# Graph layer with gated update: bf16 parts for the bias terms and counts, and a picked tile's products in two portions

## The diff under test

Counts and biases become exact sums of bf16 parts. A window's counts are split by ACT into two bf16 parts (one more ACTIVATE a group), and L755's one product becomes two accumulating bf16 products. The bias vectors (folded `b2`, and `bg`, `bt`) are split once by DVE into three bf16 parts each, placed by DMA into rows 64 to 66 and 96 to 98 of a zeroed 128 x 257 bf16 tile `biasw`. `cblk` becomes 128 x 128 bf16: rows 0 and 32 hold the two parts of the clipped count, rows 64 to 66 whether a node has any edge, rows 96 to 98 ones. So three DVE operations build it in place of one, and the bias product moves from `pa` after division by the count into `px`, where it isn't divided. The new `node_bias` runs after `node_x` in slot 3, with `count_rows` put ahead of `pick_sources` on DVE. A picked tile's 75 products are given to PE in two portions: 36 at the old place, and 39 at the start of the next slot's `pre_products`, with `pre_done` only after the second.

```diff
@@ count_use, on ACT, after silu
-                nc.scalar.activation(cnt_use[DE:P, j:j + 1].bitcast(F32R), cnt_win[DE:P, j:j + 1],
-                                     ACT.Copy).then_inc(cnt_kept, 1)
+                nc.scalar.activation(cnt_use[DE:P, j, 0:1], cnt_win[DE:P, j:j + 1], ACT.Copy).then_inc(cnt_half, 1)
+                act.wait_ge(cnt_half, i * NG + (j + 1))
+                nc.scalar.activation(cnt_use[DE:P, j, 1:2], cnt_use[DE:P, j, 0:1], ACT.Identity,
+                                     bias=cnt_win[DE:P, j:j + 1], scale=-1.0).then_inc(cnt_kept, 1)
@@ agg_products
-                nc.tensor.matmul(pagg[j % SUMS][:, WIN:2 * WIN],
-                                 lhsT=cnt_use[DE:P, j:j + 1].bitcast(F32R).to_broadcast([WIN, P]),
-                                 rhs=ident[DE:P, DE:P].bitcast(F32R), start=True, stop=True).then_inc(agg_done, 1)
+                for k in range(2):
+                    mm = nc.tensor.matmul(pagg[j % SUMS][:, WIN:2 * WIN],
+                                          lhsT=cnt_use[DE:P, j, k:k + 1].to_broadcast([WIN, P]),
+                                          rhs=ident16[DE:P, DE:P], start=(k == 0), stop=(k == 1))
+                mm.then_inc(agg_done, 1)
@@ node_x, node_bias
                 if not first(m):
-                    pe.wait_ge(xg_ready, b)
-                nc.tensor.matmul(px[s][:, 0:2 * D], lhsT=xT_blk[s][:, :], rhs=wx[:, :],
+                    pe.wait_ge(gt_ready, b)
+                nc.tensor.matmul(px[s][:, 0:2 * D], lhsT=xT_blk[s][:, :], rhs=wx[:, :], start=True, stop=False)
+
+            def node_bias(b, s, m):
+
+                if isinstance(b, int):
+                    pe.wait_ge(bias_in, 32)
+                pe.wait_ge(cblk_ready, b + 1)
+                nc.tensor.matmul(px[s][:, 0:2 * D], lhsT=cblk[s][:, :], rhs=biasw[:, 0:2 * D], start=False, stop=True)
+                nc.tensor.matmul(px[s][:, 2 * D:2 * D + 1], lhsT=cblk[s][:, :], rhs=biasw[:, 2 * D:2 * D + 1],
                                  start=True, stop=True).then_inc(node_x_mm, 1)
@@ node_agg
-                pe.wait_ge(cblk_ready, b + 1)
...
-                nc.tensor.matmul(pa[s][:, 2 * D:2 * D + 1], lhsT=cblk[s][VR - 1:VR, :], rhs=ones[VR - 1:VR, 0:1],
-                                 start=True, stop=True)
-                nc.tensor.matmul(pa[s][:, 0:2 * D], lhsT=ablk[s][:, :], rhs=w2a[:, :], start=True, stop=False)
-                nc.tensor.matmul(pa[s][:, 0:2 * D], lhsT=cblk[s][:, :], rhs=vec[:, :],
-                                 start=False, stop=True).then_inc(node_mm, 1)
+                nc.tensor.matmul(pa[s][:, 0:2 * D], lhsT=ablk[s][:, :], rhs=w2a[:, :],
+                                 start=True, stop=True).then_inc(node_mm, 1)
@@ pre_products
-                    for b in range(NB):
-                        for k in range(PIECES):
-                            mm = nc.tensor.matmul(pre[j][:, PC * D:(PC + 1) * D], lhsT=pick[q][:, b, :],
...
-                mm.then_inc(pre_done, 1)
+                    picked_rows(j, 0, HALF)
+                else:
+                    mm.then_inc(pre_done, 1)
@@ PE's body
+                    if near(i, j, 1) and (j + 1) % NG in PICKED and not first(near(i, j, 1)[0]):
+                        picked_rows((j + 1) % NG, HALF, NB).then_inc(pre_done, 1)
                     if near(i, j, 2) and not first(near(i, j, 2)[0]):
                         pre_products(*near(i, j, 2))
                     if j == 3 and closed(i) is not None:
                         node_x(*in_turn(closed(i)))
+                        node_bias(*in_turn(closed(i)))
@@ count_rows, on DVE
-                nc.vector.tensor_scalar(cblk[s][:, :], aggcnt[0:VR, 1, bass.ds(b * P, P)], floor[:, 0:1], None,
-                                        ALU.max).then_inc(cblk_ready, 1)
+                blk = bass.ds(b * P, P)
+                nc.vector.tensor_scalar(cblk[s][HI:LO + 1, :], aggcnt[HI:LO + 1, 1, blk], 1.0, None,
+                                        ALU.max).then_inc(cnt_ready, 1)
+                nc.vector.tensor_scalar(cblk[s][SOME:SOME + PIECES, :], aggcnt[SOME:SOME + PIECES, 1, blk], 0.0, None,
+                                        ALU.is_gt).then_inc(cnt_ready, 1)
+                dve.wait_ge(cnt_ready, b * 2 + 2)
+                nc.vector.scalar_tensor_tensor(out=cblk[s][LO:LO + 1, :], in0=aggcnt[LO:LO + 1, 1, blk], scalar=1.0,
+                                               in1=cblk[s][LO:LO + 1, :], op0=ALU.max,
+                                               op1=ALU.subtract).then_inc(cblk_ready, 1)
@@ gate_sum: the reciprocal of the counts now reads px and waits for xg_ready
+                dve.wait_ge(xg_ready, b + 1)
+                nc.vector.reciprocal(rcp[s][:, :], px[s][:, 2 * D:2 * D + 1]).then_inc(chain[s], 1)
+                after(s, m, 1, per)
                 dve.wait_ge(node_mm, b + 1)
```

More of the change, by code:

```diff
@@ L28 @@
 CLOSE = 3
-VR = 33
+BR = 128
+HI, LO, SOME, EACH = 0, 32, 64, 96
 PICKED = (1, 3)
@@ L68, in gnn_kernel @@
     PC = GT - 1
+    HALF = NB // 2
     with ExitStack() as ctx:
@@ L94, in gnn_kernel @@
         b2c = sb("b2c", [P, 1])
-        vec = sb("vec", [VR, 2 * D])
+        vec = sb("vec", [1, 4 * D])
+        vec_rest = sb("vec_rest", [1, 4 * D])
+        vec_parts = sb("vec_parts", [1, PIECES, 4 * D], BF16)
+        biasw = sb("biasw", [BR, 2 * D + 1], BF16)
         b1_bc = sb("b1_bc", [P, D])
@@ L118, in gnn_kernel @@
         aggcnt = sb("aggcnt", [P, 2, NP])
-        floor = sb("floor", [VR, 1])
         pst = sb("pst", [P, 2, NB, D])
@@ L124, in gnn_kernel @@
         cnt_win = sb("cnt_win", [P, NG])
-        cnt_use = sb("cnt_use", [P, NG])
+        cnt_use = sb("cnt_use", [P, NG, 2], BF16)
+        ident16 = sb("ident16", [P, P], BF16)
         dstb = sb("dstb", [P, NG, GT * P], I32)
@@ L142, in gnn_kernel @@
         ablk = [sb(f"ablk{s}", [P, P]) for s in range(NS)]
-        cblk = [sb(f"cblk{s}", [VR, P]) for s in range(NS)]
+        cblk = [sb(f"cblk{s}", [BR, P], BF16) for s in range(NS)]
         xg = [sb(f"xg{s}", [P, 2 * D]) for s in range(NS)]
@@ L212, in gnn_kernel @@
         prep = sem("prep")
-        PREP = 18
+        PREP = 22
         bad_ready = sem("bad_ready")
@@ L236, in gnn_kernel @@
         ohT_ready = sem("ohT_ready")
+        cnt_half = sem("cnt_half")
         cnt_kept = sem("cnt_kept")
+        vec_split = sem("vec_split")
+        bias_in = sem("bias_in")
+        cnt_ready = sem("cnt_ready")
         oh_ready = sem("oh_ready")
@@ L498, in load_weights @@
             def load_weights():
-                act.wait_ge(vec_zero, 1)
                 for dst_ap, src_ap in ((wx[:, 0:D], Wg[0:D, :]), (wx[:, D:2 * D], Wt[0:D, :]),
                                        (wa[:, 0:D], Wg[D:2 * D, :]), (wa[:, D:2 * D], Wt[D:2 * D, :]),
-                                       (vec[VR - 1:VR, 0:D], bg), (vec[VR - 1:VR, D:2 * D], bt),
+                                       (vec[0:1, 2 * D:3 * D], bg), (vec[0:1, 3 * D:4 * D], bt),
                                        (w2T[:, :], W2T), (b2c[:, :], b2)):
@@ L511, in halve @@
                 act.wait_ge(wgt_in, 16 * 8)
-                for w in (wx[:, 0:D], wa[:, 0:D], vec[VR - 1:VR, 0:D]):
+                for w in (wx[:, 0:D], wa[:, 0:D], vec[0:1, 2 * D:3 * D]):
                     nc.scalar.activation(w, w, ACT.Copy, scale=0.5).then_inc(half, 1)
@@ L518, in keep_fold, with place_bias @@
                 nc.scalar.activation(w2a[:, :], pfold[:, 0:2 * D], ACT.Copy).then_inc(fold_ready, 1)
-                nc.scalar.activation(vec[0:1, :], pfold[0:1, 2 * D:4 * D], ACT.Copy).then_inc(fold_ready, 1)
+                nc.scalar.activation(vec[0:1, 0:2 * D], pfold[0:1, 2 * D:4 * D], ACT.Copy).then_inc(fold_ready, 1)
+            def place_bias():
+                act.wait_ge(vec_split, 4)
+                act.wait_ge(vec_zero, 2)
+                for row, lo in ((SOME, 0), (EACH, 2 * D)):
+                    act.dma_start(biasw[row:row + PIECES, 0:2 * D],
+                                  vec_parts[0:1, :, lo:lo + 2 * D]).then_inc(bias_in, 16)
             act.wait_ge(flag_ready, 1)
@@ L593, in body @@
                         out_store(act, closed(i, 3))
+                    if isinstance(i, int) and i == 2 and j == 1:
+                        place_bias()
             with act.If(bad_v == 0):
@@ L602, in _ @@
                 nc.scalar.activation(parts[:, 1, :, :], rest, ACT.Copy).then_inc(part_ready[1], 1)
-                run_iterations(act, body, {2: halve, 3: keep_fold})
+                run_iterations(act, body, {1: halve, 2: keep_fold})
                 stage_tanh(*in_turn(LAST - 1))
-                stage_xg(*ENDING)
                 act.wait_ge(added, ITERS * NG)
                 stage_copy(*ENDING)
+                stage_xg(*ENDING)
                 stage_tanh(*ENDING)
@@ L705, in pre_products @@
                 if j in PICKED:
-                    q = PICKED.index(j)
                     if isinstance(i, int) and i == 1:
```

(79 more changed lines are left out.)

## The program it belongs to

```python
msg_in = concat([x[src], x[dst], edge_attr])            # 53125 x 320
messages = silu(msg_in @ W1 + b1) @ W2 + b2
aggregated = segment_sum(messages, dst)                 # 3125 x 128
count = segment_sum(ones, dst)
aggregated = aggregated / clip(count, 1)[:, None]
gate_in = concat([x, aggregated])
gate = sigmoid(gate_in @ Wg + bg)
transform = tanh(gate_in @ Wt + bt)
updated = gate * x + (1 - gate) * transform
out = layernorm(x + (normalize(updated) * gamma + beta))
```

## Where the time went without the edit

| | busy us | share of the span |
|---|---|---|
| PE matmul | 517.2 | 95% |
| PE weight load (PEld, overlaps PE) | 482.5 | 88% |
| DVE | 394.8 | 72% |
| POOL (GpSimd) | 361.1 | 66% |
| ACT | 277.5 | 51% |

### One profiled run, no edit

One profiled execution on the slowest core, in us unless ns is written; L12 is line 12 of the kernel. 1 busy time (PEld: TensorE's weight loads), 2 busy tenths in 40 slices (PEclk: granted clock), 3 DMA queues, 4 the chain that ended last, 5 costly groups with the idle time before them and its releaser, 6 DMA issues.

```text
span 547.1 us, 18972 instructions
## 1 busy us (share of the span) xinstructions
PE 517.2 (95%) x5892; PEld 482.5 (88%) x5892; DVE 394.8 (72%) x1238; ACT 277.5 (51%) x702; POOL 361.1 (66%) x372
## 2 busy tenths in 40 slices
PE   5868999999999999999999999999999999999970
PEld 4868999999999999999999999999999999999950
DVE  8854635867777787877777787777777787777666
ACT  3636555455546535554654556455446645544410
POOL 5786675777677677767776766776676677777200
PEclk9997999999999999999999999999999999999965
DMA  7945444445444444444444454444454454544100
GB/s 226 316 136 139 122 124 117 125 125 134 115 119 124 124 123 130 132 115 125 115 127 121 129 131 120 125 113 128 120 127 130 124 127 106 138 116 126 45 6 14
DMA packets 64587, 67.79 MB, mean 124 GB/s; under 512 B 20096, under 2 KB 44625, under 8 KB 64561
## 3 DMA queue, kind: packets, MB, share of 16 engines
q1 hardware_dynamic: 47453, 40.04, 25.3%
q0 software_dynamic: 11712, 24.01, 18.2%
q10 hardware_dynamic: 5396, 3.42, 2.3%
HBM read 62.53 MB, written 4.89 MB: 123 GB/s over the span
## 4 chain that ended last, share of the span: by engine, by line
PE 89%; DMA 3%; DVE 3%; SPq 3%; issue 1%; ACT 0%; DVEq 0%
PE pre L713 38%; PE pre L703 20%; PE pagg L752 16%; PE pagg L755 4%; PE pna L692 3%; PE pna L693 3%; PE pnx L679 2%; DMA w1d<-in_W 2%; PE pna L690 1%; DMA src_d<-src 1%; PE pre L649 1%; SPq L356 1%; DMA win<-pdst_d 1%; SPq L366 1%; SPq L400 0%
## 5 line engine op out<-in xcount | busy, mean ns | idle before, releaser
L454 POOL DMA_INDIRECT gath<-psrc_d,idx x350 | 344.7, 985 | 140.6 <-issue 102.1
L713 PE MATMUL pre<-parts,pick 128*128 128x128 bf16 x3750 | 218.3, 219 | 0.0
L713 PEld LDWEIGHTS pre<-parts,pick 128*128 128x128 bf16 x3750 | 214.6, 98 | 0.6
L564 ACT ACTIVATE h<-pre 128x512 f32<-128x512 f32 x104 | 61.7, 593 | 174.3 <-DVE pre L1010 165.1
L703 PE MATMUL pre<-win,lhs 128*128 128x128 f32 x800 | 117.3, 290 | 1.7 <-issue 1.7
L703 PEld LDWEIGHTS pre<-win,lhs 128*128 128x128 f32 x800 | 98.1, 193 | 12.6 <-issue 9.4
L752 PE MATMUL pagg<-onehot,h 128*128 128x64 f32 x832 | 107.7, 273 | 0.0
L1018 DVE TENSOR_TENSOR pick<-srcb,node_ids 128x640 bf16<-128x640 uint16 x250 | 107.0, 491 | 0.2 <-issue 0.2
L752 PEld LDWEIGHTS pagg<-onehot,h 128*128 128x128 f32 x832 | 104.6, 194 | 2.3 <-issue 1.1
L1030 DVE TENSOR_TENSOR aggcnt<-aggcnt,pagg 128x128 f32 x104 | 29.6, 285 | 71.4 <-PE pagg L755 70.9
L546 ACT ACTIVATE lhs<-dstb,base_col 64x512 f32<-64x512 int32 x104 | 73.3, 705 | 6.2 <-DMA lhs<-in_efT 5.6
(11 more groups left out here) (125 smaller groups left out, 359.2 us busy)
## 6 DMA issues: line engine op xcount, KB each, us to landing
dstb<-in_dst_flat SPq DMA_DIRECT2D x100, 128.0 KB
lhs<-in_efT SPq DMA_DIRECT2D x100, 128.0 KB
gath<-psrc_d,idx POOLq DMA_INDIRECT x350
win<-pdst_d SPq DMA_DIRECT2D x104, 32.0 KB
srcb<-src_d SPq DMA_DIRECT2D x50, 32.0 KB
xT_blk<-in_xT SPq DMA_DIRECT2D x25, 64.0 KB, 2.0
x_all<-in_x SPq DMA_DIRECT2D x25, 64.0 KB, 2.0
xT_all<-in_xT SPq DMA_DIRECT2D x6, 256.0 KB, 7.5
```

What stands on the lines that cost most here:

```text
L454: nc.gpsimd.indirect_dma_start(out=gath[:, j, c, :], out_offset=None, in_=psrc_d, in_offset=bass.IndirectOffsetOnAxis(ap=idx[:, j, c:c + 1 ...
L564: nc.scalar.activation(h[:, j, :, :], pre[j][:, :].rearrange("p (c f) -> p c f", f=D), ACT.Silu).then_inc(h_ready, 1)
L713: mm = nc.tensor.matmul(pre[j][:, PC * D:(PC + 1) * D], lhsT=pick[q][:, b, :], rhs=parts[:, k, b, :], start=False, stop=(b == NB - 1 and k ...
```

## Measured

The edit saved 5.2% of the run time.

The kernel after took 519.95 us (median of 4 runs, 519.62 to 521.22), beside 549.0 us for the kernel before in the same comparison (4 runs, 547.12 to 550.18). The ratio is 0.948, 95% interval 0.945 to 0.951. The profiled execution has a span of 518.0 us, 29.1 us less than before.

A forecast was written before the change was run, and what follows sets the result against it. PE was taken to bound the loop at 19.09 us an iteration; counts 12 us and bias and column products 19 us save 31 us, less 2 to 4 us for GpSimd and DVE and about 1 us for the start: 522 us, range 515 to 533.

The forecast's parts named there:

- Bias terms: Column and bias products at a node block: as bf16 they take 0.77 us less, 25 times, 19 us.
- Counts: Count product on PE: two bf16 products need 0.11 us instead of 0.23, 0.12 us less, 104 times, 12 us.
- The two portions take nothing from PE, since it does not idle on that order.: Picked tile's products on PE: splitting them evens out the slots but brings no time.
- The end of the kernel hardly changes.: End of the kernel, after the loop: almost no change in time, no size given.
- GpSimd was said to come close to PE: Gathers in the loop: 17.9 us an iteration, about PE's need; 2 to 4 us charged for it and DVE.
- small waits: DVE in the loop: two more small operations ahead of the bias product bring PE waits of little size.
- The rival: Picked tile's late end exposes add and silu on PE: 25 times 0.45 us more, 560 us; chance of slower 0.03.
- waits and the start: Losses set against the gain: 2 to 4 us for GpSimd and DVE, about 1 us for the longer start.

## Afterwards

### Why the prediction was right or wrong

The forecast was 522 us (515 to 533); the kernel went from 549.0 to 519.95 us. The total was right, but of its terms one held by its sum and not by its parts, one was far too large, and two that were set near zero were not.

The main cause of the gain is the float32 bias and column products that left PE's sequence (19.4 us with the portions there), and it could be had in full only together with the two portions. With both on the old counts the kernel took 523.1 us, with the portions alone 542.5 us, with the bias terms alone 536.5 us, where the kernel before took 547.6 us in the same comparison: 24.4 us together, 11.0 and 5.1 us each by itself.

- Bias terms, forecast at 0.77 us in each of 25 blocks, 19 us. With the portions on both sides they brought 19.4 us (542.5 to 523.1 us), and the iteration fell by 0.82 us (19.01 to 18.19 us). The sum held, under a condition that the forecast did not state, and with two misses that cancel. The two bf16 products make the stretch from group 2's to group 3's count product 0.22 us longer (4.65 to 4.87 us), where the forecast had 0.17; and the node product ahead of the old bias product, which was not to change, costs some 0.1 us less now that no product of 33 rows follows it.
- Counts, forecast at 0.12 us, 104 times, 12 us. They brought 3.2 us (523.1 us without them against 519.95 with them, from two comparisons; 3.8 us by the loops of the traces). This is the term that was mis-sized. The pair of 64-column bf16 products was put at 0.11 us, twice the 57 ns of products in a long row of equal ones; it holds the sequence for 0.16 us, against the 0.22 to 0.23 us of the product of before. That is 0.06 us each and 0.24 us an iteration, 6 us in all, and of these the loop shows 0.15 (18.19 to 18.04 us).
- "The two portions take nothing from PE, since it does not idle on that order." This step failed. It read the idle time of the kernel before, in which PE was full, and took it for that of a kernel whose PE has 1 us less to do, and whose DVE and ACT have more. With the portions undone in the kernel after, it took 537.8 us, 17.9 us more. There the iteration is 18.93 us, and no engine is full: PE's count product of group 1 releases DVE, DVE goes on for 9.1 us in order up to the add of group 0, ACT follows with silu, counts and a one-hot, PE then starts group 3, and only behind its 75 products comes group 1 again. The portions put 39 of the 75 behind group 1's sums, which shortens this ring by 2.2 us (an estimate: 39 times 57 ns), below PE's own 18.0 us. Two things show the ring. With ACT's one-hot moved ahead of the silu, and no portions, the iteration fell from 18.93 to 18.43 us with the same work on DVE; with the portions the same move left it at 18.02 us. And in the iterations that are written out ahead of the hardware loop, the kernel without the portions needs 17.93 us: there DVE's same instructions take 7.95 us in place of 9.09, as it is idle between them for 0.71 us and not for 1.73. In the kernel before, the ring was shorter (DVE's part 8.06 us) and PE's sequence longer, so that PE came to the one-hot 1.5 us after it was ready, and the ring did not show.
- "The end of the kernel hardly changes." It became 3.9 us shorter. The portions make most of it, 3.4 us put alone into the kernel before and 3.6 us taken out of the kernel after: with them alone, PE's wait for the last block but one fell from 2.50 to 0.36 us, and the products behind it took 0.70 us at full clock where they had taken 1.22 us at half.
- GpSimd was said to come close to PE and charged, with DVE, 2 to 4 us. Its gathers still keep their 1.25 us spacing (0.94 and 0.30 us idle), and 14 of them are 17.5 us of an 18.04 us iteration, but no wait of PE in the loop is put down to them. What is lost against the best iteration (17.95 us) is 0.09 us in each, 2 us, and it lies in the stretch of the bias product. DVE's last count operation ends there just as PE comes to it, and the later it ended the longer that stretch mostly was, so this is most likely DVE. The forecast's small waits for DVE's two added operations did come; no run changes them alone.
- The rival, in which a late picked tile exposes add and silu on PE and the kernel takes 560 us, did not happen. DVE waits for the late tiles only in the first five iterations (seven times, 10.4 us in all), where PE's next use is far enough away; behind them it comes to a tile after its end. There PE starts group 3 0.3 us after the one-hot is ready. It is the order without portions that exposes add and silu.

The errors cancelled: 9 us too much for the counts, against 5 us for the portions alone (3.4 of them at the end) that were put at nothing, and 3 to 5 us charged for waits and the start, of which some 2 us came. A total inside the range did not show that the steps were right; only the single changes did.

### What to carry to other kernels

When a change shortens the engine that is full, work out the length of the ring that runs through the other engines and back to it, in the order in which each takes its work, before charging nothing for "order", and add to it what the change gives those engines to do. Here the ring was some 17.6 us under a full engine at 19.08; the change shortened the engine to 17.93 and lengthened the ring to 18.93. Idle time between one engine's instructions counts in a ring as work does: 1.0 us of DVE's, present in the hardware loop and absent where the iterations are written out, was enough to put the ring above the engine. In a ring, look for the longest piece of work on the full engine that stands ahead of what releases the others, and split it there. Change one part at a time in both surroundings (alone, and taken out of the whole): the two answers differed here by 8 us for the bias terms and by 13 us for the portions.

### What the runs showed of the hardware

- Two bf16 products of 64 rows and 64 columns between float32 products of 128 rows hold PE's sequence for 0.16 us, 80 ns each, against 57 ns for one of 128 by 128 in a row of 75. Whether the change of type or of rows costs it is not separated.
- The weight load behind a float32 product of 256 columns (two passes) came after 0.33 us when both products had 128 rows: 302.02 to 302.35 and 303.95 to 304.28 us in the kernel after, with a bf16 product next, and 298.92 to 299.25 us in the kernel before, with a float32 product next. It came after 0.63 us when one of the two had 33 rows, whatever the type of the next one. The timeline of the run with the portions alone, PE's weight loads:

```profile
315.00 0.30 PEld L693 LDWEIGHTS pna<-w2a,ablk 128*128 128x128 f32 x2
315.63 0.29 PEld L694 LDWEIGHTS pna<-vec,cblk 33*128 33x128 f32 x2 [0.33 <-issue]
316.26 2.18 PEld L719 LDWEIGHTS pre<-parts,pick 128*128 128x128 bf16 x39 [0.33 <-issue]
```

  Where the load came early, the row of 39 bf16 loads behind it took 2.38 us in place of 2.18, so 0.2 us of the 0.3 only moved and 0.1 us is gained.
- The same 28 DVE instructions took 7.95 us in an iteration that is written out and 9.09 us in one of the hardware loop, with 0.71 and 1.73 us of idle time between them.
- ACT's second count operation, one element wide with its bias taken from memory, takes 292 ns, and the plain copy beside it 203 ns. The Trainium skill (ScalarE: Activation LUTs, What ACT_TABLE_LOAD costs) puts each such operand at about 93 ns; the difference of 89 ns here agrees.
- The kernel before spread over 6.8 us in 13 runs (544.84 to 551.62) and the kernel after over 1.6 us in 4. I did not look into why.
